# The row numbers of a one-hot comparison read from a PSUM bank, and the experts' up products in one bank instead of two

**Profiler page.** How to read it: one execution, slowest core, us unless ns; L and a number is a source line. 1 busy time by engine, 2 the same in 40 slices (tenths; PEclk the granted TensorE clock), 3 DMA queues, 4 the chain that set the end, 5 groups by cost and what they waited for, 6 DMA issues and landing times.

```text
span 3224.2 us, 52890 instructions
## 1 busy us (share of the span) xinstructions
PE 2289.9 (71%) x10441; PEld 1592.8 (49%) x10441; DVE 1951.6 (61%) x4868; ACT 1174.0 (36%) x3627; POOL 2031.4 (63%) x2064
## 2 busy tenths in 40 slices
PE   1747777777777777614378888888888888889820
PEld 1524444444444444414356666666666666666610
DVE  3758788888888887769243444444444444444459
ACT  1613333333333333204234444444444444444310
POOL 0267777777777777400377777777777777777500
PEclk7968888888888887855579999999999999999855
DMA  8444444444444455453412222222222222222259
GB/s 212 112 115 134 124 132 134 132 135 123 133 132 134 129 145 141 114 121 95 90 36 54 56 56 56 56 49 54 56 53 55 56 56 56 56 56 56 39 124 283
DMA packets 256091, 318.22 MB, mean 99 GB/s; under 512 B 105591, under 2 KB 201490, under 8 KB 255756
## 3 DMA queue, kind: packets, MB, share of 16 engines
q1 hardware_dynamic: 175980, 181.68, 20.4%
q0 software_dynamic: 79808, 133.69, 19.1%
HBM read 259.79 MB, written 54.14 MB: 97 GB/s over the span
## 4 chain that ended last, share of the span: by engine, by line
POOL 32%; issue 12%; DVE 9%; PE 7%; DMA 2%; ACT 1%; DVEq 1%; SPq 0%; POOLq 0%; ACTq 0%
POOL LOOP L725 32%; PE BANK L1123 3%; DVE X L1744 2%; PE BANK L1142 2%; DVE LOOP L1663 1%; PE BANK L1083 1%; DMA LOOP<-f_table,IDXB 1%; PE BANK L1200 1%; DVE STAT L1670 1%; DMA BODY<-y_rows 1%; DVE BODY L1663 1%; DVE X L1667 0%; DVE X L1666 0%; DVE X L1665 0%; PE BANK L1093 0%
## 5 line engine op out<-in xcount | busy, mean ns | idle before, releaser
L725 POOL DMA_INDIRECT LOOP<-f_table,IDXB x1136 | 1117.2, 983 | 351.3 <-issue 343.8
L725 POOL DMA_INDIRECT LOOP<-g_table,IDXB x880 | 869.5, 988 | 339.1 <-issue 315.9
L1123 PE MATMUL BANK<-LOOP 128*128 128x96 f32 (+1 forms) x4032 | 950.1, 368 | 75.6 <-DVE LOOP L1493 47.4
L1123 PEld LDWEIGHTS BANK<-LOOP 128*128 128x128 f32 x4032 | 664.8, 207 | 285.7 <-issue 135.5
L846 ACT ACTIVATE LOOP<-BANK 32x24 f32<-32x24 f32 (+1 forms) x1008 | 268.6, 273 | 590.0 <-PE BANK L1123 578.7
L1132 PE MATMUL BANK<-BODY,LOOP 128*128 (+1 forms) x1088 | 397.5, 486 | 0.0
L1503 DVE SCALAR_TENSOR_TENSOR XLR<-XS 32x256 f32<-32x256 f32 (+1 forms) x126 | 52.5, 416 | 552.1 <-ACT XS L876 552.1
L838 ACT ACTIVATE LOOP<-ERS 125x12 bf16 (+1 forms) x1008 | 218.5, 217 | 375.6 <-issue 335.1
L1493 DVE TENSOR_TENSOR LOOP<-LOOP,BANK 125x24 f32 x568 | 100.9, 178 | 401.2 <-ACT LOOP L846 327.5
L1480 DVE TENSOR_TENSOR LOOP<-LOOP,BANK 128x512 f32<-128x512 f32 x440 | 297.7, 676 | 0.2 <-ACT LOOP L889 0.2
L1093 PE MATMUL BANK<-IDF,EC 128*32 128x128 f32 (+1 forms) x504 | 94.7, 319 | 239.8 <-ACT EC L872 239.8
(11 more groups left out here) (291 smaller groups left out, 2683.7 us busy)
## 6 DMA issues: line engine op xcount, KB each, us to landing
LOOP<-local_rows SPq DMA_DIRECT2D x126, 512.0 KB
y_rows<-ELR SPq DMA_DIRECT2D x68, 375.0 KB
LOOP<-f_table,IDXB POOLq DMA_INDIRECT x1136
BODY<-y_rows SPq DMA_DIRECT2D x18, 896.0 KB
LOOP<-g_table,IDXB POOLq DMA_INDIRECT x880
X<-in_x SPq DMA_DIRECT2D x17, 560.0 KB
g_table<-LOOP SPq DMA_DIRECT2D x50, 128.9 KB
LOOP<-y_rows SPq DMA_DIRECT2D x7, 896.0 KB
```

What stands on the lines that cost most here:

```text
L725: pool.indirect_dma_start(out=R[gat][:, a.r, k, s, 0:gat.W0], out_offset=None, in_=table[gat], in_offset=bass.IndirectOffsetOnAxis(ap=IDXB ...
L1123: last = pe.matmul(BANK[:, op_bank(gat, a, s), 0:n], S[:, s % 4, k, :], rows, start=(k == 0), stop=(k == 1))
```

**Starting point.**

| | us |
|---|---|
| median of the timed runs | 3232.55 |
| the profiled execution | 3226.05 |
| its span in the trace | 3224.2 |
| TensorE busy in the span | 2289.9 (71%) |
| VectorE busy | 1951.6 (61%) |
| GpSimd busy | 2031.4 (63%) |
| ScalarE busy | 1174.0 (36%) |
| stretch 2400 to 2560 us (second loop): TensorE, VectorE, ScalarE, GpSimd busy | 141.72, 71.03, 75.82, 122.47 |
| VectorE in the stretch 100 to 1160 us (first loop) | 856.67 of 1060 |

**Computes.**

```python
def gat(x, src, dst, el, er):                 # both attention layers have this form
    e = leaky_relu(el[src] + er[dst], 0.2)    # with a loop from each node to itself
    ee = exp(e - segment_max(e, dst)[dst])
    alpha = ee / (segment_sum(ee, dst)[dst] + 1e-16)
    return segment_sum(Wh[src] * alpha[:, :, None], dst)

x = x + gat_8_heads_of_32(layernorm(x))       # 100,000 edges, 6250 nodes, x is 6250 x 256
y = layernorm(x)
scores = layernorm(gat_4_heads_of_4(y))       # 131,072 edges; mean over the heads: 4 scores
w, i = softmax of the best 2 of the 4 scores
x = x + sum over 4 experts e of  g[e] * (gelu(y @ W1[e] + b1[e]) @ W2[e] + b2[e])
```

**Modification.** Bank 5 holds the row numbers in the second loop.

One product at the start of the second loop writes the row numbers 0 to 127 to bank 5, on all partitions, as the first loop has them in bank 1, and `select` reads them there instead of from the SBUF tile ROW. The up products all use bank 4, so each waits until the gelu of the one before has read the bank, where it waited for the gelu of the one before that.

```diff
-                act.activation(HH[f], BANK[:, 4 + f % 2, 0:UT * NT], ACT.Gelu, ...)
+                act.activation(HH[f], BANK[:, 4, 0:UT * NT], ACT.Gelu, ...)
...
-                wait(pe, hidden_gelu, FB * u.n + f - 1)
+                wait(pe, hidden_gelu, FB * u.n + f)
                 for k in range(2):
-                    last = pe.matmul(BANK[:, 4 + f % 2, 0:UT * NT].rearrange("p (j n) -> p j n", n=NT), W1S[...],
+                    last = pe.matmul(BANK[:, 4, 0:UT * NT].rearrange("p (j n) -> p j n", n=NT), W1S[...],
...
-                if gat is GNN:
-                    pe.matmul(BANK[:, 1, 0:P], ONES[:, :], RDIAG[:, :], start=True, stop=True).then_inc(numbers_ready, 1)
+                pe.matmul(BANK[:, 1 if gat is GNN else 5, 0:P], ONES[:, :], RDIAG[:, :], start=True, stop=True).then_inc(numbers_ready, 1)
...
-                row = BANK[:, 1, 0:P] if gat is GNN else ROW[:, :]
+                row = BANK[:, 1 if gat is GNN else 5, 0:P]
                 dve.tensor_tensor(S[:, s % 4, :, :], row.unsqueeze(1).to_broadcast([P, 2, P]),
                                   DLB[:, a.q, s, :].unsqueeze(2).to_broadcast([P, 2, P]), ALU.is_equal).then_inc(sel_ready, 1)
...
-                if gat is GNN:
-                    dve.wait_ge(numbers_ready, 1)
-                else:
+                dve.wait_ge(numbers_ready, 1 if gat is GNN else 2)
+                if gat is FFN:
                     dve.wait_ge(e_weights_loaded, 16 * 9)
```

More of the change, by code:

```diff
@@ L851, in gelu @@
                     wait(act, expert_out, u.n)
-                act.activation(HH[f], BANK[:, 4 + f % 2, 0:UT * NT], ACT.Gelu, bias=B1C[:, u.e * FB + f:u.e * FB + f + 1]).then_inc(hidden_gelu, 1)
+                act.activation(HH[f], BANK[:, 4, 0:UT * NT], ACT.Gelu, bias=B1C[:, u.e * FB + f:u.e * FB + f + 1]).then_inc(hidden_gelu, 1)
             def loop(gat):
@@ L1129, in up @@
                     pe.wait_ge(e_weights_loaded, 16 * 9)
-                wait(pe, hidden_gelu, FB * u.n + f - 1)
+                wait(pe, hidden_gelu, FB * u.n + f)
                 for k in range(2):
-                    last = pe.matmul(BANK[:, 4 + f % 2, 0:UT * NT].rearrange("p (j n) -> p j n", n=NT), W1S[:, u.e, k, f * P:(f + 1) * P],
+                    last = pe.matmul(BANK[:, 4, 0:UT * NT].rearrange("p (j n) -> p j n", n=NT), W1S[:, u.e, k, f * P:(f + 1) * P],
                                      XTA[:, bass.ds(u.b * UT, UT), k, :], start=(k == 0), stop=(k == 1))
```

**Predicted.** GpSimd's sixteen gathers a step, about 20.5 us over 71 steps, were taken to bound the second loop. Gathers shorter by 0.32 us a step, 23 us in all, with the one bank's wait hidden, gave 3212 us, between 3199 and 3237.

**Outcome.** New time over old: 0.995, so faster.

The changed kernel takes 3213.95 us (median of six runs, 3207.47 to 3217.47); the kernel before, over six runs, 3229.11 us. The ratio is 0.995, with a 95% interval of 0.9939 to 0.996: faster by 15 us, or 0.5%.

The account below looks back on a forecast made before the run.

Parts of the forecast that it names:

- GpSimd bounds the loop: Second loop: sixteen gathers a step, 985 ns each plus 0.30 us of issue, about 20.5 us, set the end.
- TensorE was close behind: Second loop: TensorE is busy 142 us in a stretch of 160 us, so close behind GpSimd.
- the select itself gains nothing and its neighbour does: Second loop: select 417 ns from PSUM, 423 now; a gather starting under it takes 1.12 us, undisturbed 0.94.
- the place of the operand decides: Second loop: stretched gathers, together 1.14 us over in one step, sit on VectorE work with all operands in SBUF.
- the first loop supports this: First loop: VectorE is far busier, mostly with one operand in PSUM, yet gathers average 988 ns, no longer.
- The size of the gain, 23 us: Second loop: gathers shorter by 0.32 us a step, over 71 steps 23 us.
- the selects' stretch: Second loop's gathers: excess over 940 ns is 0.72 us a step; the selects' 45% of it is 0.32 us.
- the 3212 us forecast: Whole kernel: expected time 3212 us, between 3199 and 3237; faster given 0.66.
- The price: Up products in one bank: the second waits some 0.75 us in each step for the first gelu.
- it would be hidden: Second loop: the 0.75 us wait should fit, barely, into ScalarE's 1.1 us a step of waiting for gathered rows.
- The slower outcome: Whole kernel: slack used up, delay paid in full, 68 x 0.75 = 51 us less 23 us, 3260 us; chance 0.12.
- The room for it: Second loop: ScalarE waits for gathered rows 72.9 us in 65 steps, taken as 1.1 us a step.

**Why the prediction was right.**

The main cause is shown: with the row numbers in SBUF, a select (VectorE's comparison that makes the one-hot matrix) that is running when GpSimd starts a gather holds that gather up, and GpSimd's sixteen gathers a step set the pace of the second loop. Of the gathers after 1700 us, 220 started under a select and took 1.024 us in the mean; with the row numbers in PSUM, 199 did so and took 0.941 us, the undisturbed length. The second loop's 1136 gathers became 17.3 us shorter together, the loop 17.4 us, and the kernel 15.2 us (3229.11 to 3213.95, ratio 0.995).

- That GpSimd bounds the loop: right. Shorter gathers came back as a shorter loop nearly one for one (17.3 and 17.4 us). That TensorE was close behind was right too: in the chain of waits of this loop, gathers are 38% now and were 68%.
- That the select itself gains nothing and its neighbour does: right. The select stays at 419 ns (423 before). With only the select's operand moved, and both banks kept for the up products, the gathers fell to 967 ns and the kernel to 0.9947 of its time before; with only the up products moved into one bank they stayed at 980 ns, and the time at 0.9997.
- That the place of the operand decides: right, and shown by adding work. An unused second comparison behind each select left the gathers at 965 ns when it read PSUM and made them 984 ns when it read SBUF.
- That the first loop supports this, as its gathers are "no longer": weak as it was argued. At 988 ns in the mean they are 5 ns longer than the second loop's 983, though its selects had read PSUM all along. Sorted by what ran at their start in the kernel before, the first loop's gathers do show the cause. The 104 that started under a select from PSUM took 0.947 us, and the 224 under the weighting of the rows, 0.68 us long with one operand in PSUM, took 0.947 us too. The 112 under the minimum and maximum steps of a sort, 0.69 us long with both operands in SBUF, took 1.131 us.
- The size of the gain, 23 us, was too high; 17.3 us was measured in the gathers. The term that was mis-sized is the selects' stretch, put at 0.32 us a step and found at 17.3/71 = 0.24. It was the product of a share read in one step and a mean over part of the loop. The mean was set against 940 ns, the shortest gather of the loop, where the median is 944. The gathers under a select, counted one by one after 1700 us, lost 220 x (1.024 - 0.941) = 18.3 us, as much as the whole saving; a count of that kind could have been made on the trace before.
- That the time came out 2 us from the 3212 us forecast is in part luck. The forecast lay 20.5 us below a time before of 3232.55 us, the median of three runs; the gain is 15.2 us, and the median of six runs before is 3229.11 us, 3.4 us lower.
- The price, the second up product waiting 0.75 us for the first gelu: the wait came, at 35.0 us in 65 steps, 0.54 us a step. That it would be hidden was right: with this part of the change alone the kernel took 3234.27 us beside 3235.06. The slower outcome, 3260 us with the delay paid in full, did not come. The room for it was counted wrongly, though. ScalarE's 72.9 us of waiting for gathered rows, taken as 1.1 us in every step, were 32 waits in 65 steps. With the one bank alone that wait fell by 16.0 us only, to 56.9, against 35.0 us of new waiting; TensorE's waits for VectorE before the products that add up the slots fell as well (44.7 to 29.5 us), and those for ScalarE before the product that makes the logits (125.4 to 115.6). That so much room was there is luck as far as the prediction goes.

In the Trainium skill, "SBUF — State Buffer", section "Who interferes with whom", a VectorE instruction with two SBUF inputs contends with a GpSimd instruction that reads SBUF, and one with at most one SBUF input, outside the two-port modes, doesn't. The trace agrees for this comparison, and the gathers read their row indices from an SBUF tile (IDXB): 1.024 us and 0.941 us for a gather that starts under it.

What stays open is whether the one bank costs a few microseconds: the two kernels with and without it, 0.995 and 0.9947 of their kernels before, lie within each other's intervals. A hint, from one profiled execution each: in the output stage at the end VectorE waited 5.4 us for loads with the change and 6.3 us with the one bank alone, 1.6 us in the kernel before and 1.0 us with the select alone. No run shows whether the bank is the cause.

**What to carry to other kernels.**

Where GpSimd issues gathers back to back and its chain sets the end, look for VectorE instructions that read two operands from SBUF, and see in the timeline how long the gathers are that start under them; moving one operand to PSUM can pay there though VectorE itself gains nothing. Count all such meetings in the trace instead of scaling up one step. And look at the second-longest chain first: after 17 us taken from GpSimd here, TensorE, ScalarE and VectorE were so close behind that 3.4 us more of VectorE in a step made the kernel 38 us slower.

**What the runs showed that was not expected.**

The stretch depends on how much of VectorE's instruction is left. Under 0.1 us left cost a gather nothing (0.941 us); 0.2 to 0.4 us left made it 1.110 us. The 12 gathers that started with 0.4 us or more left, right at the select's own start, took 0.964 us in the mean. The other way round hardly anything shows: in the kernel before, the 173 selects that started within the first 0.5 us of a gather took 0.424 us, and the 192 that started with no gather running 0.425 us. The 160 gathers in whose course a select started, with none running at their start, took 0.951 us (0.943 us in the kernel after).

The select was not the worst neighbour. The node selection, a bf16 comparison of one SBUF tile with a column, still stretches gathers in the kernel after. Timeline of one place:

```profile
2116.43 0.42 DVE L1468 TENSOR_TENSOR LOOP<-BANK,DLB 128x256 f32<-128x256 f32 x1
2116.71 0.94 POOL L725 DMA_INDIRECT LOOP<-f_table,IDXB  x1 [0.30 <-issue]
2117.65 0.75 DVE L1497 TENSOR_SCALAR LOOP<-LOOP,COL 128x2048 bf16<-128x2048 bf16 x1
2117.96 1.26 POOL L725 DMA_INDIRECT LOOP<-f_table,IDXB  x1 [0.31 <-issue]
```

The gather that starts under the select takes 0.94 us; the next, which starts 0.31 us into the node selection, takes 1.26 us, although that instruction has only one tile as input besides its column. Why it does so no run here tells. After 1700 us in the kernel after, the 47 gathers that started under a node selection took 1.086 us in the mean. Those under the two scans of the softmax, whose operands are all in SBUF, were longer still: 36 took 1.192 us and 28 took 1.106 us. So there is more stretch left in the scans than in the node selection, though with GpSimd at 38% of the loop's chain less of it may come back.
